# Statistics of three branches computed in pieces inside the delta rule's steps

### What does this kernel compute?

```python
delta_out, _S = _delta_rule_chunkwise(tp(q), tp(k), tp(v_direct), ...)   # chunk = 32
local_short = _fir(v_direct, firs)
local_long = _fir(v_direct, firl)

def _stats(x):
    mean = jnp.mean(x, -1, keepdims=True)
    var = jnp.var(x, -1, keepdims=True)
    am = jnp.mean(jnp.abs(x), -1, keepdims=True)
    l2 = jnp.linalg.norm(x, axis=-1, keepdims=True)
    return jnp.concatenate([mean, var, am, l2], -1)

stats = jnp.concatenate([_stats(t) for t in (local_short, local_long, delta_out, v_direct)], -1)
```

### What does the change do?

The sums, sums of magnitudes and sums of squares of the short, long and value branches move from the statistics stage into the delta rule. They are cut into 12 units (3 branches by 4 groups of 8 batches) of three reductions each, 36 pieces, one for each of the 36 steps; VectorE makes each behind its masking, and ScalarE squares a unit's 8 batches behind its copies in each third step, into two buffers. VectorE's and ScalarE's steps are unrolled in place of the hardware loop; the other engines keep theirs. The statistics stage keeps the delta branch and the tail. The tiles of statistics and sums are now reserved ahead of the delta rule.

```diff
@@ delta_rule
+    GB = 8
+    UNITS = 3 * B // GB
...
+        squares = m.sb("branch_squares_a", [128, 2, GB, D])
+        sq_done, sq_used = m.sem("early_sq_done"), m.sem("early_sq_used")
+        kinds = g.stats[:, :, :, :].rearrange("p b h (a k) -> p (b h) a k", k=4)
+
+        def unit(w):
+
+            n, source = divmod(w, 3)
+            r = slice(GB * n, GB * n + GB)
+            a = (0, 1, 3)[source]
+            x = (g.short[:, r, :], g.long[:, r, :], g.qkv[:, r, 2 * D:3 * D])[source]
+            return a, slice(GB * NH * n, GB * NH * n + GB * NH), x
...
+                    w = s // 3
+                    if s % 3 == 0 and w < UNITS:
+                        if w >= 2:
+                            act.wait_ge(sq_used, w - 1)
+                        act.activation(squares[:, w % 2, :, :], unit(w)[2], ACT.Square).then_inc(sq_done, 1)
...
-                steps(act, step)
+                for s in range(B + R):
+                    step(s, s % R, s // R)
...
-                steps(dve, step)
+                    w, kind = divmod(s, 3)
+                    if w < UNITS:
+                        a, n, x = unit(w)
+                        by_batch = lambda t: t.rearrange("p (b h) -> p b h", h=NH)
+                        if kind == 0:
+                            dve.tensor_reduce(by_batch(g.s1[:, a, n]), x.rearrange("p b (h d) -> p b h d", d=DH), AX.X, ALU.add)
+                        elif kind == 1:
+                            dve.tensor_reduce(by_batch(kinds[:, n, a, 2]), x.rearrange("p b (h d) -> p b h d", d=DH), AX.X,
+                                              ALU.add, apply_absolute_value=True)
+                        else:
+                            dve.wait_ge(sq_done, w + 1)
+                            dve.tensor_reduce(by_batch(g.s2[:, a, n]),
+                                              squares[:, w % 2, :, :].rearrange("p b (h d) -> p b h d", d=DH),
+                                              AX.X, ALU.add).then_inc(sq_used, 1)
+
+                for s in range(B + R):
+                    step(s, s % R, s // R)
@@ branch_statistics
-                for a in range(4):
-
-                    if a >= 2:
-                        act.wait_ge(sq_used, a - 1)
-                    act.activation(sq[:, a % 2, :].rearrange("p (b d) -> p b d", b=B), branches[a][:, :, :],
-                                   ACT.Square).then_inc(sq_done, 1)
+                act.activation(sq[:, :, :], g.delta[:, :, :], ACT.Square).then_inc(sq_done, 1)
...
-                for a in range(4):
-                    step.mark(dve.tensor_reduce(s1[:, a, :].rearrange("p (b h) -> p b h", h=NH), heads[a], AX.X, ALU.add))
-                    step.mark(dve.tensor_reduce(kinds[:, :, a, 2].rearrange("p (b h) -> p b h", h=NH), heads[a], AX.X,
-                                                ALU.add, apply_absolute_value=True))
-                    dve.wait_ge(sq_done, a + 1)
-                    dve.tensor_reduce(s2[:, a, :], sq[:, a % 2, :].rearrange("p (n d) -> p n d", d=DH),
-                                      AX.X, ALU.add).then_inc(sq_used, 1)
-                dve.wait_ge(sq_used, 4)
+                a = 2
+                step.mark(dve.tensor_reduce(s1[:, a, :].rearrange("p (b h) -> p b h", h=NH), heads, AX.X, ALU.add))
+                step.mark(dve.tensor_reduce(kinds[:, :, a, 2].rearrange("p (b h) -> p b h", h=NH), heads, AX.X,
+                                            ALU.add, apply_absolute_value=True))
+                dve.wait_ge(sq_done, 1)
+                step.mark(dve.tensor_reduce(s2[:, a, :].rearrange("p (b h) -> p b h", h=NH),
+                                            sq[:, :, :].rearrange("p b (h d) -> p b h d", d=DH), AX.X, ALU.add))
```

More of the change, by code:

```diff
@@ L745, in branch_statistics @@
     with Memory(nc) as m:
[L746 to L751, removed]
+        sq = m.sb("branch_squares", [128, B, D])
+        s1, s2 = g.s1, g.s2
+        sq_done, dve6, sum_done, l2_done = m.sem("br_sq_done"), m.sem("dve6"), m.sem("br_sum_done"), m.sem("l2_done")
+        heads = g.delta[:, :, :].rearrange("p b (h d) -> p b h d", d=DH)
         kinds = g.stats[:, :, :, :].rearrange("p b h (a k) -> p (b h) a k", k=4)
@@ L1929, in build @@
             g.delta = g.skew[:, 0:B, :]
+            g.stats = m1.sb("branch_stats", [128, B, NH, 16])
+            g.s1, g.s2 = m1.sb("branch_sum", [128, 4, B * NH]), m1.sb("branch_sumsq", [128, 4, B * NH])
             delta_rule(nc, io, g)
-            g.stats = m1.sb("branch_stats", [128, B, NH, 16])
             branch_statistics(nc, io, g)
```

### Where does the old version spend its time?

How to read it: one execution, slowest core, us unless ns; L and a number is a source line. 1 busy time by engine, 2 the same in 40 slices (tenths; PEclk the granted TensorE clock), 3 DMA queues, 4 the chain that set the end, 5 groups by cost and what they waited for, 6 DMA issues and landing times. The chain is left out here.

```text
span 1544.8 us, 28584 instructions
## 1 busy us (share of the span) xinstructions
PE 1182.8 (77%) x9307; PEld 700.7 (45%) x9332; DVE 1010.4 (65%) x1657; ACT 707.2 (46%) x2140; POOL 419.9 (27%) x420
## 2 busy tenths in 40 slices
PE   4995613777701994488888878888888779999998
PEld 2663301255500773255555542333333234666667
DVE  4443476034386387477776764999999835776776
ACT  1334402433341352388888863666666324222230
POOL 1222277373000000000000001889898900000000
PEclk9995556855555996599999996999999968999999
DMA  3001262722100000300000000000000030000000
GB/s 94 0 0 19 36 218 94 247 59 55 40 0 6 1 1 23 93 1 0 0 0 0 0 27 1 0 1 1 0 0 1 0 124 0 8 7 7 7 7 21
DMA packets 64826, 46.30 MB, mean 30 GB/s; under 512 B 38145, under 2 KB 59841, under 8 KB 64193
## 3 DMA queue, kind: packets, MB, share of 16 engines
q1 hardware_dynamic: 59538, 39.86, 8.9%
q10 hardware_dynamic: 5088, 3.61, 0.7%
q0 software_dynamic: 144, 2.10, 0.3%
HBM read 35.07 MB, written 6.29 MB: 27 GB/s over the span
## 5 line engine op out<-in xcount | busy, mean ns | idle before, releaser
L1319 ACT ACTIVATE exp_scores<-p_score,neg_score_max 128x128 f32<-128x128 f32 x512 | 182.7, 387 | 27.8 <-DVE neg_score_max L1382 27.8
L1560 PE MATMUL p_slots_in<-logits,x_slots_in 128*128 128x512 f32 x256 | 133.9, 615 | 30.1 <-ACT x_slots_in L1625 22.5
L1836 ACT ACTIVATE exp_t<-p_comb 128x512 f32<-128x512 f32 x128 | 76.4, 597 | 162.6 <-PE p_comb L1795 128.9
L1804 PEld LDWEIGHTS p_y<-slots_out,exp_t 128*128 128x128 f32 x1024 | 130.8, 192 | 38.3 <-issue 30.9
L1552 PE MATMUL p_logit<-phi_t,x_slots_in_t 128*128 128x512 f32 x256 | 137.4, 627 | 1.3 <-ACT logits L1606 0.8
L1510 POOL TENSOR_TENSOR logits<-logits,slot_max 128x2048 f32<-128x2048 f32 x32 | 116.5, 3641 | 65.5 <-DVE neg_expert_max L1649 41.2
L1793 PE MATMUL p_comb<-x_t,phi_t 128*128 (+1 forms) x256 | 132.5, 600 | 2.0 <-POOL slot_sel L1783 1.8
L1804 PE MATMUL p_y<-slots_out,exp_t 128*128 128x128 f32 x1024 | 131.2, 275 | 1.2
L1649 DVE TENSOR_REDUCE neg_expert_max<-logits 128x32 f32<-128x2048 f32 x32 | 119.2, 3724 | 0.0
L1520 POOL TENSOR_TENSOR logits<-logits,dispatch_sums 128x2048 f32<-128x2048 f32 x32 | 116.5, 3643 | 0.0
L1319 ACT ACTIVATION_READ_ACCUMULATOR exp_scores<-p_score,neg_score_max 128x1 f32 x512 | 115.9, 226 | 0.0
(11 more groups left out here) (254 smaller groups left out, 2371.7 us busy)
## 6 DMA issues: line engine op xcount, KB each, us to landing
toeplitz<-in_fir_taps SPq DMA_DIRECT2D x16, 1024.0 KB, 9.9
kt_qt_b<-qkv SPq DMA_DIRECT2D x32, 128.0 KB, 2.0
expert_w<-in_expert_w SPq DMA_DIRECT2D x1, 4096.0 KB
x_res<-in_x SPq DMA_DIRECT2D x4, 512.0 KB, 11.2
scratch_blocks<-diag_blocks SPq DMA_DIRECT2D x32, 64.0 KB, 1.8
low<-scratch_blocks SPq DMA_DIRECT2D x1, 2048.0 KB
scratch_inv<-inv POOLq DMA_DIRECT2D x1, 2048.0 KB, 7.2
inv_blocks<-scratch_inv SPq DMA_DIRECT2D x128, 16.0 KB, 1.7
```

Of the source, the lines that this page charges most:

```text
L1319: ins = act.activation(e[:, u, h, :], p_s[k][:, j * S:(j + 1) * S], ACT.Exp, bias=nmx[:, u, h:h + 1], accum_out=sm[:, u, h:h + 1])
L1560: mm = pe.matmul(p_x[q][:, :], xs[:, (v - USE) % 2, :], lg[:, (v - USE) % NL, 512 * q:512 * q + 512], start=False, stop=True, skip_group_c ...
L1804: mm = pe.matmul(p_y[u][:, j * D:(j + 1) * D], ec[:, u, k, j * S:(j + 1) * S], g.yt[:, k, :], start=k == 0 and j == 0, stop=k == ET - 1, s ...
```

### What were the times without the change?

| | before |
|---|---|
| time, median of 3 | 1550.18 us |
| profiled execution: time, span | 1547.16 us, 1544.8 us |
| PE busy | 1182.8 us (77%) |
| DVE (VectorE) busy | 1010.4 us (65%), 1657 instructions |
| ACT (ScalarE) busy | 707.2 us (46%), 2140 instructions |
| granted TensorE clock, mean | 0.845 |

### What was predicted before the run?

The prediction took VectorE's twelve reductions to bound the statistics stage (52.1 us); nine leave the path and fit free into the delta rule's idle time. 1550.2 - 39.0 = 1511 us, between 1504 and 1518.

### What happened to the run time?

New time over old: 0.9764, so faster.

The changed kernel takes 1511.2 us (median of 4 runs, 1509.48 to 1515.6) where the kernel before took 1549.26 us beside it (median of 4, 1546.88 to 1552.22): ratio 0.9764, 95% interval 0.9746 to 0.9782, 38 us less by the medians and 37 us by the ratio (34 to 39). Predicted were 1511 us, in 1504 to 1518.

The account below looks back on a forecast made before the run.

Parts of the forecast that it names:

- the sum of the prediction: Statistics stage: nine of twelve full-size VectorE reductions leave the path, 9 x 4.33 = 39.0 us, all of which should show.
- That the pieces would fit behind the masking: Delta rule steps: 36 reductions of 128x1024, 1.22 us each, fit VectorE's idle time, so steps keep their length.
- The room: Delta rule step: VectorE idles 2.19 us between masking and next z; a 1.22 us piece leaves 0.97 us unused.
- ScalarE's room: Delta rule: a 1.06 us activation fits behind ScalarE's copies of y, next ones about 3.7 us later, every third step.
- That the place is what makes them free: Delta rule step: the piece stands behind VectorE's masking, so TensorE's Grams are not held up.
- are released as early as before: Delta rule step: TensorE's Grams are not delayed, since the piece stands behind the masking; 0.97 us stays unused.
- the prediction's strongest way to the other side: Delta rule: pieces run much slower or delay z; 3.3 us in each of 36 steps makes 1550 to 1555 us; slower: 0.01.
- shorten a step by a trace of control work: Delta rule steps: unrolling may save a trace of time per step; no size given, put into the range.
- the ring: Delta rule step: rest z, masking of the Grams, TensorE's next Grams, rest product, then z again.
- TensorE's clock, for which the range kept a reserve: Later stages: they may see TensorE's clock a little otherwise; no size given, put into the range.

### Why was the prediction right, and which of its steps missed?

The main cause: the statistics stage was VectorE's alone, and nine of its twelve full-size reductions left it. From its first reduction to its square root it took 52.1 us before and takes 13.2 us now, 38.95 us less; the sum of the prediction had 9 x 4.33 = 39.0 us. No engine goes on to the next stage before that block ends, so this went through to the end: the gate stage's first copy of transposed statistics starts at 450.5 us instead of 488.4, 37.9 us earlier, and the profiled execution has a span 37.6 us shorter. The 1 us between 38.95 and 37.9 is 0.25 us ahead of the first z, 0.6 us in the steps and 0.2 us between the square root and the gate. The measured gain is 38 us by the medians, ratio 0.9764 (0.9746 to 0.9782), which is 34 to 39 us.

In each step of the delta rule VectorE forms the rest z and masks the Gram matrices, TensorE then makes the next Grams and the next rest product, and the next z waits for that. That the pieces would fit behind the masking: right, and shown. The room was read as 2.19 us of VectorE's idle time against 1.22 us for a piece, 0.97 us to be left, and 0.96 us is left. That these two agree so closely is luck: in the unrolled steps the idle time without a piece is 2.09 us, and a piece takes only 1.13 us of it, as the next instruction starts 1.13 us behind its start though it is shown with 1.21 us. ScalarE's room was read up to its next copies of y, but its copy of an output comes first; its 1.74 us of idle time ahead of that copy before took the 1.06 us square, and 0.73 us is left. With the pieces and the squares left out altogether the kernel took 1509.16 us (ratio 0.976, 0.9739 to 0.9781, against 0.9764 with them), no difference that can be measured, at the same step of 3.74 us in the middle. With every piece made twice, 41 us of additional work at 1.13 us for each, it took 1514.24 us: a middle step stayed 3.74 us, though VectorE was never idle before z there.

That the place is what makes them free: right. With the same pieces between z and the masking the kernel took 1539.85 us, 29 us more, since TensorE's next Grams wait for the masking and the next z waits for what TensorE does behind the Grams. A step grew from 3.74 to 4.64 us, with 2.09 us of idle time ahead of z. In this ring of waits VectorE's idle time could be filled only behind the instruction that releases TensorE; the prediction's sentence that the Grams "are released as early as before" carried the sum.

That the pieces might run slower beside GpSimd, the prediction's strongest way to the other side: they don't. The pieces that make plain sums (L762 of the changed kernel) take 7.25 us for six of them while GpSimd works on its products of v and beta, which end at 367 us, and 7.25 us for six in the later half, where it hardly works (0.96 us of 62); columns: stretch, its length, VectorE's busy time in them, granted clock, DMA share, GB/s:

```profile
304.00:366.00 62.00, 7.25 (x6) 0.50 0.24 57
366.00:428.00 62.00, 7.25 (x6) 0.50 0.18 43
```

The Trainium skill, page "SBUF — State Buffer", section on SBUF's two separate sides, says that GpSimd and VectorE block each other at a shared pair of ports only when VectorE runs in a two-port mode or reads two SBUF inputs; and the page "VectorE: DVE Perf Modes", in its tier table, has tensor_reduce in the 1x mode alone. By these rules a reduction with its one input can't collide, and the two equal halves agree. At the clock of 0.96 GHz that the second page gives, one element in each cycle would be 1.04 ns, an estimate from its figure; the trace agrees, as from 1.21 us for 1024 elements to 4.41 us for 4096 is 1.04 ns for each element.

Two small steps missed. The first is the one on the loop: unrolling was said to be able to "shorten a step by a trace of control work". It lengthened the middle steps from 3.68 to 3.74 us. With the unrolling alone the kernel took 1552.26 us against 1547.73 us (ratio 1.0032, 1.0021 to 1.0043). In its trace z starts 0.1 us sooner behind the rest product, but the masking starts 0.43 us after z instead of 0.26: it comes behind TensorE's outputs, which still read the tile that it writes, in both kernels, mostly 0.06 to 0.08 us behind their end before and 0.13 us unrolled. Why that grew isn't settled. Two longer steps of the kernel before (3.94 and 4.14 us) are not found in the changed kernel, so that all steps together are 0.6 us longer after the change. The greater part of those 5 us lies in later, untouched stages and isn't explained: from the gate's first statistics to the last weight load of the mixture it is 1055.6 us with the unrolling alone, 1052.1 us before and 1052.3 us in the changed kernel, so nothing of it is seen in the last. Measured against the kernel with the unrolling alone, the move of the nine reductions gives 41 us, and some 3 us of these are that unexplained part.

The second is the ring, which the prediction drew as z, masking, Grams, rest product and z again. The outputs, which it left out, are what the masking waits for last in the middle steps of the unrolled kernels: without outputs, in the first steps, the masking starts 0.20 us behind z and a step takes 3.51 us; with them it is 0.43 and 3.74 us. So z may come a little late at no cost, and the room is larger than the idle time ahead of z. With every piece made twice z came 0.08 us later behind the rest product, the masking started 0.34 us behind z, and the step kept its 3.74 us.

TensorE's clock, for which the range kept a reserve, changed nothing that shows. With the stage 39 us shorter, the clock stays at 0.50 of full speed, 1.2 GHz, over the whole of the delta rule and the statistics, and in the gate stage's first 56 us its mean is 0.87, against 0.88 before; it rises as far behind the gate's start as before: in the first 12 us it is 0.50 in both kernels, with TensorE busy for 4.1 us of them after and 4.3 us before, and in the next 4 us its mean is 0.75 after and 0.77 before.

### What carries over to other kernels?

Look for a stage that one engine alone binds, with a stage ahead of it that is a ring of waits through several engines. Work of the bound stage whose inputs are ready can be free in the ring, as it was here, if it stands behind the instruction that releases the others and is shorter than the idle time there; read both from the rows of one step, not from busy shares. The Trainium skill, page "Perfetto Trace Analysis", section "Optimization Strategy", says that interleaving regimes whose most contended engine differs may improve performance; here that was worth 38 of 1549 us, and in the wrong place of the same step 29 of them were gone. Cut the pieces to the room measured: here a second piece in each step, which no longer left any idle time, still cost only 3 to 4 us.

### What did the runs show that was not expected?

Two reductions in a row start 1.13 us apart though each is shown with 1.21 us, so that two of them, 2.26 us, fit almost wholly into the 2.09 us of idle time that an unrolled step has without them. And unrolling the two engines' loops alone, with no change in the work, made the kernel 0.3% slower (ratio 1.0032, 1.0021 to 1.0043), of which the delta rule's steps show 0.76 us; the cross attention's exponentials, whose code is the same, spread over 1.9 us more in that trace. What links the two wasn't tried. The kernel without the pieces has single steps of up to 4.11 us that the others don't show, and these aren't explained either.
